# A routed layer whose tiles are written out, with the bias added by VectorE on the way out of PSUM

## The chip, the cores and the metric

The kernel runs on one core of one Trainium2 chip. The metric is device microseconds for one execution of the whole program.

## The reference

The input x is 4 sequences of 2048 tokens of 256 channels. Two layers follow each other, each as x + layernorm(layer(layernorm(x))): a Mamba block, and a routed linear layer. The change touches the second alone:

```
scores = einsum('sp,tp->st', position_code, sign(tile_sigs))   # 2048 positions x 8 experts
idx    = argmax(scores, axis=-1)                               # one expert for each position
y      = W[idx[s]] @ x[b, s] + b[idx[s]]                       # W: 8 x 256 x 256, b: 8 x 256
out    = x + layernorm(y)            # the x at the input of y is layernorm(x)
```

The expert depends on the position alone, so the four sequences of a position share it.

## The kernel before, in words

Everything is float32. The Mamba block takes the kernel until about 1796 us: chunks of 512 tokens, with an order of the steps on each engine that is written out by hand in tables. At its end x after the first layer (x1) lies in HBM as 2048 rows of 4 x 256 values, one row a position.

The routed layer sorts positions by expert. Each expert's positions are padded to multiples of 128, and 23 tiles (NTILE) of 128 positions hold them all; a table gives each tile's rows, and tile_exp each tile's expert. The weights of all experts (w_ffn) and the biases (b_ffn, on one partition) are loaded by SyncE during the last chunk (L485, L486). One tile goes like this, with k its number:

- POOL: set_row(k) copies the tile's 128 row numbers (L642); gather(k) fetches 128 rows x 4 KB by an indirect DMA (L647) into one of 6 buffers gx.
- VectorE and ScalarE: g_stat (L1375) and g_aggregate (L1382, L1384) take mean and variance of each row and sequence, g_root (L825) and g_invert (L1389, L1391) make scale and shift, g_apply (L831) writes the normed rows gn.
- TensorE: transposes(k) (L1082) turn gn, 8 blocks; ScalarE's g_evacuate (L838) copies them from PSUM to gT in two halves.
- TensorE: for each half ("pair") of the tile's four sequences a matmul of a row of ones with the expert's bias (L1094) starts the accumulation in PSUM, and four matmuls (L1098) add gT times the expert's weights. The expert's number comes into a register of TensorE by value_load, once a tile.
- VectorE: o_stat (L1402), two for each half, straight from PSUM; o_aggregate, o_invert as above. ScalarE: o_root (L843), and o_apply (L849), which reads PSUM and writes go, one of 3 buffers.
- VectorE: add_x1 (L1413) adds gx. POOL: scatter(k) writes the four sequences by four indirect DMAs (L656).

The trace prints a buffer by the name of the memory that it reuses: hb is gx and gn, dt is go, xnT is gT, xc is w_ffn, xr is b_ffn, xf the row of ones, y and turn are the PSUM banks; params (eye) are the transposes' identity.

Each engine works through its own list in order and waits on semaphores, so the order of a list is part of the schedule. For tile k in the steady state, before:

- POOL: gather(k+4); wait for add_x1(k); scatter(k), four DMAs; set_row(k+5).
- VectorE: o_invert(k-1); g_stat(k+2), which waits for its gather; g_aggregate(k+2); o_stat(k) 0 and 1; g_invert(k+2); add_x1(k-1); o_stat(k) 2 and 3; o_aggregate(k).
- ScalarE: o_root(k-1); o_apply(k-1); g_root(k+2); g_evacuate(k+1); g_apply(k+2).
- TensorE: value_load; bias and matmuls of half 0; transposes(k+1); bias and matmuls of half 1.

A helper, `tiles`, writes out the first 6 tiles, runs tiles 6 to 17 as a hardware loop of two turns, and writes out the last 5. Four gathers (and the one of POOL's tile 0) are issued before the first scatter.

Of the kernel before, what the change touches and what calls it, by code (L numbers as in the profile page):

```python
# [5 lines left out]
P = 128  # L6
# [7 lines left out]
NM = DM // P  # L14
# [125 lines left out]
def sandwich(nc, x, params_in, in_w, xp_w, dt_w, out_w, ln_w, ln_b, code, sigs, route_in, rows_in, norow_in,  # L140
# [9 lines left out]
    with ExitStack() as ctx:  # L150
# [106 lines left out]
        b_ffn = flat(xr)[0:1, 0:NE * DM].rearrange("p (e o) -> p e o", e=NE)  # L257
        ones_row = flat(xf)[0:1, 0:P]
# [70 lines left out]
        ones_set = sem("ones_set")  # L329
        row_set = sem("row_set")  # L330
        gather_due = sem("gather_due")
        scatter_due = sem("scatter_due")
# [12 lines left out]
        g_mult = sem("g_mult")  # L345
        o_stats = sem("o_stats")
# [54 lines left out]

        def tiles(eng, body):
            for k in range(GB):
                body(k, 0, k, k, NTILE)
            with eng.Fori(1, NTILE // GB) as i:
                for j in range(GB):
                    body(GB * i + j, i, j, NTILE, NTILE)
            for k in range(NTILE // GB * GB, NTILE):
                body(k, k // GB, k % GB, NTILE, NTILE - 1 - k)
# [4 lines left out]
        def _(sp):  # L414
# [48 lines left out]
            for c in range(NCH):  # L463
# [4 lines left out]
                for g in range(G):  # L468
# [26 lines left out]
        def _(pool):  # L495
# [174 lines left out]
            def tile(k, turn_of, i, before, after):  # L670
                if after >= GATHER_AHEAD:
                    gather(k + GATHER_AHEAD, (i + GATHER_AHEAD) % GB)
                scatter(k, i)
                if after > GATHER_AHEAD:
                    ahead = i + GATHER_AHEAD + 1
                    set_row(k + GATHER_AHEAD + 1, turn_of + ahead // GB, ahead % GB)

            tiles(pool, tile)

        @block.scalar  # L680
        def _(act):
# [140 lines left out]
            def g_root(k):  # L822
                act.wait_ge(g_var, k + 1)
# [3 lines left out]
            def g_apply(k, i):  # L827
# [6 lines left out]
            def g_evacuate(k, i):  # L834
# [10 lines left out]
            def o_apply(k, turn_of, i):  # L845
# [7 lines left out]
            act.wait_ge(gathered[0], 16)  # L853
            g_root(0)
            g_apply(0, 0)
            act.wait_ge(gathered[1], 16)
            g_root(1)
            g_apply(1, 1)
            g_evacuate(0, 0)

            def tile(k, turn_of, i, before, after):
                if before > 0:
                    o_root(k - 1)
                    o_apply(k - 1, turn_of - (i == 0), (i - 1) % GB)
                if after > 1:
                    g_root(k + 2)
                if after > 0:
                    g_evacuate(k + 1, i + 1)
                if after > 1:
                    g_apply(k + 2, (i + 2) % GB)  # L870

            tiles(act, tile)
            o_root(NTILE - 1)
            o_apply(NTILE - 1, (NTILE - 1) // GB, (NTILE - 1) % GB)

        @block.tensor
        def _(pe):
# [196 lines left out]
            pe.wait_ge(wf_loaded, 32)  # L1074
            pe.wait_ge(ones_set, 1)

            def transposes(k, i):
                for h in range(NM):
                    pe.wait_ge(g_normed, BATCH * (k + 1))
                    wait(pe, g_evac, NM * (k - 1) + h + 1)  # L1080
                    for b in range(BATCH):
                        last = nc.tensor.transpose(y[h][:, P * b:P * (b + 1)],  # L1082
                                                   gn[i % 2][:, b, P * h:P * (h + 1)], eye[:])
                    last.then_inc(g_turned, 1)

            transposes(0, 0)

            def tile(k, turn_of, i, before, after):
                e = pe.value_load(tile_exp[0:1, bass.ds(k, 1)], min_val=0, max_val=NE - 1)
                pe.wait_ge(g_evac, NM * (k + 1))  # L1090
                wait(pe, o_normed, BATCH * (k - 1))
                for pair in range(2):
                    both = po[i % 2][pair][:, :].rearrange("p (b o) -> p b o", b=2)
                    nc.tensor.matmul(both, ones_row, b_ffn[:, bass.ds(e, 1), :].broadcast_to([1, 2, DM]), start=True,  # L1094
                                     stop=False)
                    for b in (2 * pair, 2 * pair + 1):
                        for h in range(NM):
                            last = nc.tensor.matmul(both[:, b % 2, :], gT[i % 2][:, h, P * b:P * (b + 1)],  # L1098
# [403 lines left out]
```

## Time and profile before

| | us |
|---|---|
| median of 3 runs | 2007.16 (2005.51 to 2007.37) |
| profiled execution: its own time | 2004.51 |
| profiled execution: span of the trace | 2002.7 |
| first gather of the routed layer issued | 1796.22 |
| first scatter of the routed layer issued | 1826.51 |
| last scatter issued | 1997.74 |

Times in rows are microseconds from the span's start. PE is TensorE's matmuls, PEld its weight loads (which overlap them), DVE is VectorE, ACT ScalarE, POOL GpSimd, SPq SyncE's queue. Instructions that only the sequencer handles (waits, semaphores, registers) aren't counted as busy. A row of the timeline merges neighbours of one kind (x4 is four of them), and in brackets stands the idle time of the engine ahead of it, with what ended it. Engines overlap, so a busy share doesn't say what sets the end; the chain of waits does: from the last instruction back to what released it, step by step. "issue" there is time in which nothing that the profile shows was waited for. A float32 matmul appears as two records.

### The profile page before, as it was taken

To read this page: it belongs to the slowest core of one execution; us is meant where nothing else is said; L and a number is where in the kernel's file an instruction comes from. 1 tells how busy PE (TensorE), PEld (TensorE's weight loads), DVE (VectorE), ACT (ScalarE), POOL (GpSimd) and SP (SyncE) were. 2 spreads that over 40 slices of the span, in tenths; PEclk is the share of its full clock that TensorE was granted. 3 is DMA by queue.
4 is the path that set the end of the run, shared out by engine and by line. 5 is a ranking of instruction groups with operands and counts; after the bars stand their busy time and mean duration, and the time that the engine had idled before them with its cause. 6 is when DMAs were issued, how large, how long until landed. Compare 5 with 4: busy or idle time off the path is not lost. (4 is left out here: it accounts for less than half of the span.)

```text
span 2002.7 us, 33722 instructions
## 1 busy us (share of the span) xinstructions
PE 1892.9 (95%) x11880; PEld 1443.3 (72%) x11881; DVE 1751.0 (87%) x2521; ACT 1761.5 (88%) x2880; POOL 1678.4 (84%) x945
## 2 busy tenths in 40 slices
PE   7889999999999999999999999999999998958996
PEld 4567778787777777777778787777777777745654
DVE  5888999999989999999999999989899998866675
ACT  2998999999999999999999999999999998846665
POOL 0598797989898998989898989898998989773766
PEclk9999999999999999999999999999999999988999
DMA  2111111121112111021212111211121110322231
GB/s 75 58 49 43 49 39 42 48 68 45 65 48 67 47 59 57 30 86 33 80 38 75 38 65 43 70 48 65 48 65 37 40 62 32 127 69 68 96 103 50
DMA packets 75844, 116.52 MB, mean 58 GB/s; under 512 B 12901, under 2 KB 38001, under 8 KB 75393
## 3 DMA queue, kind: packets, MB, share of 16 engines
q1 hardware_dynamic: 67442, 97.61, 15.6%
q0 software_dynamic: 8240, 16.81, 2.6%
q8 instruction: 94, 1.54, 0.3%
q14 instruction: 68, 0.56, 0.1%
HBM read 100.72 MB, written 20.99 MB: 61 GB/s over the span
## 5 line engine op out<-in xcount | busy, mean ns | idle before, releaser
L573 POOL TENSOR_TENSOR hb<-hb,cc 128x2048 f32<-128x2048 f32 x255 | 1161.1, 4556 | 57.6 <-DVE hb L1184 37.0
L1184 DVE TENSOR_TENSOR_SCAN hb<-dA,state,bx 128x512 f32<-128x512 f32 x768 | 946.8, 1265 | 68.4 <-PE bx L958 66.5
L734 ACT ACTIVATE dA<-dt,neg_a 128x512 f32<-128x512 f32 x1024 | 732.3, 715 | 40.7 <-DVE hb L1184 37.7
L746 ACT ACTIVATE v<-uT,bT 128x512 f32<-128x512 f32 x1020 | 726.5, 712 | 0.0
L958 PEld LDWEIGHTS bx<-params,v 128*128 128x128 f32 x4096 | 479.7, 141 | 291.3 <-issue 152.9
L958 PE MATMUL bx<-params,v 128*128 128x128 f32 x4096 | 622.1, 276 | 37.5 <-ACT v L746 20.2
L974 PE MATMUL y<-params,hb 128*128 128x128 f32 x4080 | 591.6, 274 | 7.7 <-POOL hb L573 7.6
L974 PEld LDWEIGHTS y<-params,hb 128*128 128x128 f32 x4080 | 475.6, 142 | 10.4 <-POOL hb L573 9.7
L1184 DVE TENSOR_TENSOR_SCAN hb<-dA,bx 128x512 f32<-128x512 f32 x256 | 301.2, 1207 | 39.0 <-PE bx L958 38.3
L907 PE MATMUL turn<-xr,conv_diag 128*128 128x512 f32 x384 | 187.0, 598 | 3.7 <-DVE xc L1139 3.7
L656 POOL DMA_INDIRECT out<-dt,row x92 | 92.4, 1005 | 59.9 <-DVE dt L1413 34.7
L902 PE MATMUL turn<-xnT,w_in 128*128 128x512 f32 x256 | 128.6, 612 | 0.9 <-DVE xnT L1151 0.9
L926 PE MATMUL turn<-xnT,w_in 128*128 128x512 f32 x256 | 128.5, 594 | 0.0
L938 PE MATMUL turn<-w_out,yg 128*128 128x256 f32 x480 | 123.5, 380 | 0.0
L566 POOL COPY state<-hb 128x4 f32<-128x4 f32 x192 | 36.5, 190 | 101.7 <-DVE hb L1184 100.5
L907 PEld LDWEIGHTS turn<-xr,conv_diag 128*128 128x128 f32 x384 | 63.9, 192 | 39.2 <-issue 33.9
L938 PEld LDWEIGHTS turn<-w_out,yg 128*128 128x128 f32 x480 | 81.8, 190 | 6.1
L691 ACT ACTIVATE xc<-turn,cb_half 128x512 f32<-128x512 f32 x64 | 43.7, 682 | 38.8 <-DVE turn L1134 37.8
L537 POOL TENSOR_TENSOR spt<-dt,xc 128x512 f32<-128x512 f32 x60 | 75.6, 1284 | 0.0
L531 POOL TENSOR_TENSOR dt<-dt,spt 128x512 f32<-128x512 f32 x60 | 74.7, 1282 | 0.0
L965 PE MATMUL y<-skip_diag,xc 128*128 128x128 f32 x512 | 68.0, 276 | 0.0
L965 PEld LDWEIGHTS y<-skip_diag,xc 128*128 128x128 f32 x512 | 62.2, 192 | 0.5 <-DVE yg L1173 0.3
(171 smaller groups left out, 2118.5 us busy)
## 6 DMA issues: line engine op xcount, KB each, us to landing
cc<-c_scratch SPq DMA_DIRECT2D x256, 256.0 KB, 3.2
xf<-in_x SPq DMA_DIRECT2D x17, 512.0 KB, 3.6
xb<-in_x SPq DMA_DIRECT2D x15, 512.0 KB, 4.8
x_rows<-ob SPq DMA_DIRECT2D x15, 512.0 KB, 3.2
xc<-in_ffn_w SPq DMA_DIRECT2D x1, 2048.0 KB
out<-dt,row POOLq DMA_INDIRECT x92, 2.4
w_in<-in_in_w SPq DMA_DIRECT2D x1, 1024.0 KB, 6.9
w_out<-in_out_w SPq DMA_DIRECT2D x1, 512.0 KB, 5.6
```

The lines of the kernel that those rows point to most:

```text
L573: nc.gpsimd.tensor_tensor(hb[:, g % HB], hb[:, g % HB], cc[:, j % NCC:j % NCC + 1, :].broadcast_to([P, ND, T]), ALU.mult).then_inc(hc_done, 1)
L656: nc.gpsimd.indirect_dma_start(out=out_rows, out_offset=bass.IndirectOffsetOnAxis(ap=row[i][:], axis=0), in_=go[i % 3][:, DM * b:DM * (b + ...
L734: nc.scalar.activation(dA[:, unit % NDA, :], dt[c % 2][:, d, :], ACT.Exp, scale=neg_a[:, d, g:g + 1]).then_inc(da_done, 1)
L746: nc.scalar.activation(v[j % NV][:, m, :], uT[:, m, :], ACT.Copy, scale=bT[k % 2][:, m, s:s + 1]).then_inc(v_done, 1)
L902: last = nc.tensor.matmul(dst[:], w_in[:, i, P * d:P * (d + 1)], xnT[k % NX][:, i, :], start=(i == 0), stop=end)
L907: last = nc.tensor.matmul(dst[:], conv_diag[:, d, i, :], xr[:, d, i + 1:i + 1 + T], start=(i == 0), stop=end)
L926: last = nc.tensor.matmul(dst[:], w_in[:, i, col:col + P], xnT[k % NX][:, i, :], start=(i == 0), stop=end)
L938: nc.tensor.matmul(o, yg[:, b, P * m:P * (m + 1)], w_out[:, b, :], start=(b == 0), stop=False)
L958: last = nc.tensor.transpose(bx[unit % 2][:, P * m:P * (m + 1)], v[j % NV][:, m, P * d:P * (d + 1)], eye[:])
L965: last = nc.tensor.matmul(y[m][:, P * d:P * (d + 1)], xc[c % 2][:, d, P * m:P * (m + 1)], skip_diag[:, d, :], start=(d == 0), stop=False)
L974: last = nc.tensor.matmul(y[m][:, P * d:P * (d + 1)], hb[:, g % HB, d, P * m:P * (m + 1)], eye[:], start=False, stop=(n == UNITS - 1), is_ ...
L1184: nc.vector.tensor_tensor_scan(hb[:, g % HB, n % ND, :], dA[:, unit % NDA, :], bx[unit % 2][:], state[:, n:n + 1] if c % PER else 0.0, ALU ...
```

## The change

- The bias matmuls go (L1094, and with them the row of ones). b_ffn is loaded to all 128 partitions instead of one, with a semaphore of its own.
- VectorE adds the bias as it takes a half out of PSUM (o_bias) and writes the sum to go. The expert's number for that is loaded into a register of VectorE, once for each half. o_stat and o_apply then read go instead of PSUM.
- TensorE loads its register once for each half too; it does both halves and then transposes(k+1), which wait for gn sequence by sequence. The wait of TensorE for a free PSUM bank is now on o_bias.
- VectorE's order: g_stat ahead of o_invert; the whole output of the tile (two halves) ahead of add_x1.
- ScalarE's order: g_root ahead of o_apply.
- POOL: set_row(k+5) between the second and the third DMA of scatter(k); a counter step ahead of the scatters goes.
- All 23 tiles are written out on every engine. The start's special steps become turns -2 and -1 of the same list.
- The wait for a free go buffer moves from ScalarE's o_apply to VectorE's o_bias.

```diff
-        b_ffn = flat(xr)[0:1, 0:NE * DM].rearrange("p (e o) -> p e o", e=NE)
-        ones_row = flat(xf)[0:1, 0:P]
+        b_ffn = flat(xr)[:, 0:NE * DM].rearrange("p (e o) -> p e o", e=NE)
...
-                        sp.dma_start(b_ffn, ffn_b).then_inc(wf_loaded, 16)
+                        sp.dma_start(b_ffn, ffn_b.broadcast_to([P, NE, DM])).then_inc(bf_loaded, 16)
...
-            def scatter(k, i):
-                pool.wait_ge(o_done, k + 1)
-                pool.sem_inc(scatter_due, 1)
-                for b in range(BATCH):
+            def scatter(k, i, batches):
+                for b in batches:
...
-                if after >= GATHER_AHEAD:
-                    gather(k + GATHER_AHEAD, (i + GATHER_AHEAD) % GB)
-                scatter(k, i)
-                if after > GATHER_AHEAD:
-                    ahead = i + GATHER_AHEAD + 1
-                    set_row(k + GATHER_AHEAD + 1, turn_of + ahead // GB, ahead % GB)
-
-            tiles(pool, tile)
+            for k in range(NTILE):
+                if k + GATHER_AHEAD < NTILE:
+                    gather(k + GATHER_AHEAD, (k + GATHER_AHEAD) % GB)
+                pool.wait_ge(o_done, k + 1)
+                scatter(k, k % GB, range(0, 2))
+                ahead = k + GATHER_AHEAD + 1
+                if ahead < NTILE:
+                    set_row(ahead, ahead // GB, ahead % GB)
+                scatter(k, k % GB, range(2, BATCH))
...
                 act.wait_ge(o_shifted, k + 1)
-                wait(act, scattered[(i - 3) % GB], 16 * BATCH * (turn_of + (i >= 3)))
                 for b in range(BATCH):
-                    nc.scalar.activation(go[i % 3][:, DM * b:DM * (b + 1)],
-                                         po[i % 2][b // 2][:, DM * (b % 2):DM * (b % 2 + 1)], ACT.Identity,
+                    nc.scalar.activation(go[i % 3][:, DM * b:DM * (b + 1)], go[i % 3][:, DM * b:DM * (b + 1)], ACT.Identity,
                                          bias=o_shift[:, b:b + 1], scale=o_rs[:, b:b + 1]).then_inc(o_normed, 1)
...
+            for k in range(-2, NTILE + 1):
+                if 0 <= k - 1 < NTILE:
                     o_root(k - 1)
+                if 0 <= k + 2 < NTILE:
                     g_root(k + 2)
+                if 0 <= k - 1 < NTILE:
+                    o_apply(k - 1)
+                if 0 <= k + 1 < NTILE:
+                    g_evacuate(k + 1)
+                if 0 <= k + 2 < NTILE:
+                    g_apply(k + 2)
...
+            def mult(k, pair):
+                both = po[k % 2][pair][:, :].rearrange("p (b o) -> p b o", b=2)
+                e = pe.value_load(tile_exp[0:1, k:k + 1], min_val=0, max_val=NE - 1)
+                if pair == 0:
+                    pe.wait_ge(g_evac, NM * (k + 1))
+                wait(pe, biased, 2 * (k - 2) + pair + 1)
+                for b in (2 * pair, 2 * pair + 1):
+                    for h in range(NM):
+                        last = nc.tensor.matmul(both[:, b % 2, :], gT[k % 2][:, h, P * b:P * (b + 1)],
+                                                w_ffn[:, bass.ds(e, 1), h, :], start=(h == 0), stop=(h == NM - 1))
+                last.then_inc(g_mult, 1)
+
+            for k in range(-1, NTILE):
+                if 0 <= k < NTILE:
+                    mult(k, 0)
+                if 0 <= k < NTILE:
+                    mult(k, 1)
+                if 0 <= k + 1 < NTILE:
+                    transposes(k + 1)
...
+            def o_bias(k, turn_of, i, pair):
+
+                e = dve.value_load(tile_exp[0:1, k:k + 1], min_val=0, max_val=NE - 1)
+                dve.wait_ge(g_mult, 2 * k + pair + 1)
+                wait(dve, scattered[(i - 3) % GB], 16 * BATCH * (turn_of + (i >= 3)))
+                nc.vector.tensor_tensor(by_batch(go[i % 3])[:, 2 * pair:2 * pair + 2, :],
+                                        po[i % 2][pair][:, :].rearrange("p (b o) -> p b o", b=2),
+                                        b_ffn[:, bass.ds(e, 1), :].broadcast_to([P, 2, DM]), ALU.add).then_inc(biased, 1)
+
             def o_stat(k, i, b):
                 wait(dve, o_aggr, BATCH * k)
-                dve.wait_ge(g_mult, 2 * k + b // 2 + 1)
-                nc.vector.bn_stats(o_stat_sb[:, b, :],
-                                   po[i % 2][b // 2][:, DM * (b % 2):DM * (b % 2 + 1)]).then_inc(o_stats, 1)
+                dve.wait_ge(biased, 2 * k + b // 2 + 1)
+                nc.vector.bn_stats(o_stat_sb[:, b, :], go[i % 3][:, DM * b:DM * (b + 1)]).then_inc(o_stats, 1)
+
+            def o_half(k, pair):
+                o_bias(k, k // GB, k % GB, pair)
+                o_stat(k, k % GB, 2 * pair)
+                o_stat(k, k % GB, 2 * pair + 1)
...
+            for k in range(-2, NTILE + 1):
+                if 0 <= k + 2 < NTILE:
+                    g_stat(k + 2)
+                if 0 <= k - 1 < NTILE:
                     o_invert(k - 1)
+                if 0 <= k + 2 < NTILE:
                     g_aggregate(k + 2)
+                if 0 <= k < NTILE:
+                    o_half(k, 0)
+                if 0 <= k + 2 < NTILE:
+                    g_invert(k + 2)
+                if 0 <= k < NTILE:
+                    o_half(k, 1)
+                if 0 <= k - 1 < NTILE:
+                    add_x1(k - 1)
+                if 0 <= k < NTILE:
+                    o_aggregate(k)
```

## Rows read from the trace of the kernel before

**Rows 1.** Busy time by stretch: start:end, length, busy us (count) by engine, granted clock, DMA share, GB/s
```profile
1827.00:1970.00 143.00, 133.74 (x513) 86.75 (x513) 102.49 (x421) 95.81 (x217) 99.94 (x108) 0.94 0.29 93
```

**Rows 2.** Timeline of POOL: start, us, line, operation, idle before and its releaser
```profile
1826.51 1.03 POOL L656 DMA_INDIRECT out<-dt,row  x1 [23.93 <-DVE dt L1413]
...
1843.01 1.02 POOL L656 DMA_INDIRECT out<-dt,row  x1 [1.26 <-DVE dt L1413]
...
1970.24 1.01 POOL L656 DMA_INDIRECT out<-dt,row  x1 [0.30 <-issue]
...
1993.76 0.98 POOL L656 DMA_INDIRECT out<-dt,row  x1 [1.09 <-DVE dt L1413]
```

**Rows 3.** Chain that ended last, one turn of the routed loop: start, us, what
```profile
1849.38 4.71 DMA hb<-x_rows,row
...
1858.41 0.77 issue
1859.18 1.01 POOL out L656
...
1865.08 0.66 POOL hb L647
```

**Rows 4.** Timeline of DVE in the same turn, columns as in rows 2
```profile
1854.11 1.41 DVE L1375 BATCH_NORM_STATS2 stats<-hb 128x6 f32<-128x256 f32 x4 [1.71 <-DMA hb<-x_rows,row]
1855.70 0.38 DVE L1382 BATCH_NORM_AGGREGATE mv<-stats 128x2 f32<-128x6 f32 x4 [0.19 <-DVE stats L1375]
...
1856.19 0.76 DVE L1402 BATCH_NORM_STATS2 stats<-turn 128x6 f32<-128x256 f32 x2
1856.87 0.16 DVE L1389 RECIPROCAL rstd<-state 128x4 f32<-128x4 f32 x1
...
1857.14 1.22 DVE L1413 TENSOR_TENSOR dt<-dt,hb 128x1024 f32<-128x1024 f32 x1
```

**Rows 5.** Groups by shape, end stage: form and count, then busy us, mean ns, idle before
```profile
L1314 DVE TENSOR_TENSOR yg<-turn,zs 128x512 f32<-128x512 f32 x4 | 2.6, 676 | 2.5 <-issue 2.5
```

**Rows 6.** Landing of the gathers: timelines of POOL and DVE, then the DMA issues
```profile
1889.81 1.06 POOL L647 DMA_INDIRECT hb<-x_rows,row  x1 [0.82 <-POOL row L642]
...
1893.12 1.41 DVE L1375 BATCH_NORM_STATS2 stats<-hb 128x6 f32<-128x256 f32 x4 [0.87 <-DMA hb<-x_rows,row]
...
hb<-x_rows,row POOLq DMA_INDIRECT x23, 4.5
```

**Rows 7.** DVE's sequencer in the chain (end stage); timeline of PE without gathers
```profile
1779.89 0.08 issue
1779.97 0.02 DVEq L1118
...
1979.47 1.99 PE L1098 MATMUL turn<-xc,xnT 128*128 x8
1981.39 1.12 PE L1094 MATMUL y<-xr,xf 1*128 x2
```

**Rows 8.** Timeline of PE, low clock; its granted clock (fourth column); the evacuations
```profile
1805.95 1.94 PE L1082 MATMUL y<-params,hb 128*128 128x128 f32 x8 [21.46 <-ACT hb L831]
...
1811.69 3.73 PE L1098 MATMUL y<-xc,xnT 128*128 x8
...
1881.46 1.12 PE L1094 MATMUL turn<-xr,xf 1*128 x2 [1.39 <-ACT xnT L838]
...
1884.00:1886.00 2.00, 2.00 (x9) 0.50 0.27 94
...
L838 ACT COPY xnT<-y 128x512 f32<-128x512 f32 x42 | 22.4, 586 | 0.1
```

**Rows 9.** The bias load: SyncE's timeline, DMA from 1726 to 1730, POOL's timeline
```profile
1724.79 0.33 SPq L486 DMA_DIRECT2D xr<-in_ffn_b  x1
...
DMA packets 140, 1.32 MB, mean 329 GB/s; under 512 B 14, under 2 KB 14, under 8 KB 65
...
1746.94 4.56 POOL L573 TENSOR_TENSOR hb<-hb,cc 128x2048 f32<-128x2048 f32 x1 [1.81 <-DVE hb L1184]
```

More of the change, by code:

```diff
@@ L400, in nth @@
             return END_ORDER.index((i, m)) + 1
[L402 to L409, printed above, removed]
         block = ctx.enter_context(nc.Block())
@@ L825, in g_root, with g_apply @@
                 nc.scalar.activation(g_std[:], g_mv[:, :, 1], ACT.Sqrt).then_inc(g_rooted, 1)
-            def g_apply(k, i):
+            def g_apply(k):
+                i = k % GB
                 act.wait_ge(g_shifted, k + 1)
@@ L832, in g_apply, with g_evacuate @@
                                          bias=g_shift[:, b:b + 1], scale=g_rs[:, b:b + 1]).then_inc(g_normed, 1)
-            def g_evacuate(k, i):
+            def g_evacuate(k):
+                i = k % GB
                 for h in range(NM):
@@ L843, in o_root, with o_apply @@
                 nc.scalar.activation(o_std[:], o_mv[:, :, 1], ACT.Sqrt).then_inc(o_rooted, 1)
-            def o_apply(k, turn_of, i):
+            def o_apply(k):
+                i = k % GB
                 act.wait_ge(o_shifted, k + 1)
-                wait(act, scattered[(i - 3) % GB], 16 * BATCH * (turn_of + (i >= 3)))
                 for b in range(BATCH):
-                    nc.scalar.activation(go[i % 3][:, DM * b:DM * (b + 1)],
-                                         po[i % 2][b // 2][:, DM * (b % 2):DM * (b % 2 + 1)], ACT.Identity,
+                    nc.scalar.activation(go[i % 3][:, DM * b:DM * (b + 1)], go[i % 3][:, DM * b:DM * (b + 1)], ACT.Identity,
                                          bias=o_shift[:, b:b + 1], scale=o_rs[:, b:b + 1]).then_inc(o_normed, 1)
[L853 to L862, printed above, removed]
+            for k in range(-2, NTILE + 1):
+                if 0 <= k - 1 < NTILE:
                     o_root(k - 1)
-                    o_apply(k - 1, turn_of - (i == 0), (i - 1) % GB)
-                if after > 1:
+                if 0 <= k + 2 < NTILE:
                     g_root(k + 2)
[L867 to L874, printed above, removed]
+                if 0 <= k - 1 < NTILE:
[4 more added lines that the diff above has]
+                    g_apply(k + 2)
         @block.tensor
@@ L1082, in transposes @@
                         last = nc.tensor.transpose(y[h][:, P * b:P * (b + 1)],
-                                                   gn[i % 2][:, b, P * h:P * (h + 1)], eye[:])
+                                                   gn[k % 2][:, b, P * h:P * (h + 1)], eye[:])
                     last.then_inc(g_turned, 1)
[L1086 to L1098, printed above, removed]
-                                                    w_ffn[:, bass.ds(e, 1), h, :], start=False,
-                                                    stop=(b % 2 == 1 and h == NM - 1))
-                    last.then_inc(g_mult, 1)
-                    if pair == 0 and after > 0:
-                        transposes(k + 1, i + 1)
@@ L1105, in _ @@
-            tiles(pe, tile)
+            def mult(k, pair):
[9 more added lines that the diff above has]
+                last.then_inc(g_mult, 1)
@@ L1366, in _, with g_stat @@
             end_invert2(NT - 1)
[L1368 to L1371 removed]
+            dve.wait_ge(bf_loaded, 16)
+            def g_stat(k):
+                turn_of, i = k // GB, k % GB
                 dve.wait_ge(gathered[i], 16 * (turn_of + 1))
@@ L1409, in o_invert, with add_x1 @@
                 invert(k, o_mv, o_rs, o_std, o_shift, o_rooted, o_normed, o_rstd, o_shifted)
-            def add_x1(k, i):
+            def add_x1(k):
+                i = k % GB
                 dve.wait_ge(o_normed, BATCH * (k + 1))
                 nc.vector.tensor_tensor(go[i % 3], go[i % 3], gx[i], ALU.add).then_inc(o_done, 1)
-            for k in range(2):
-                g_stat(k, 0, k)
-                g_aggregate(k)
-                g_invert(k)
-            def tile(k, turn_of, i, before, after):
-                if before > 0:
+            for k in range(-2, NTILE + 1):
+                if 0 <= k + 2 < NTILE:
+                    g_stat(k + 2)
+                if 0 <= k - 1 < NTILE:
                     o_invert(k - 1)
-                if after > 1:
-                    g_stat(k + 2, turn_of + (i + 2) // GB, (i + 2) % GB)
+                if 0 <= k + 2 < NTILE:
                     g_aggregate(k + 2)
-                o_stat(k, i, 0)
-                o_stat(k, i, 1)
-                if after > 1:
+                if 0 <= k < NTILE:
+                    o_half(k, 0)
+                if 0 <= k + 2 < NTILE:
                     g_invert(k + 2)
-                if before > 0:
-                    add_x1(k - 1, (i - 1) % GB)
-                o_stat(k, i, 2)
-                o_stat(k, i, 3)
-                o_aggregate(k)
-            tiles(dve, tile)
-            o_invert(NTILE - 1)
-            add_x1(NTILE - 1, (NTILE - 1) % GB)
+                if 0 <= k < NTILE:
[4 more added lines that the diff above has]
+                    o_aggregate(k)
 def _position_code():
```

18 lines of the change are left out of this document (8 added, 10 removed).

## The prediction

> **What bounds the kernel now.** I read the stretches first. The change only touches the routed layer, which starts near 1796 us. In its steady part TensorE is busy 133.7 of 143 us, VectorE 102.5 and POOL 99.9 [rows 1], so by shares TensorE is the bound, and taking its bias matmuls away looks like a gain. POOL's timeline says how fast tiles really go. The first scatter of tile 0 starts at 1826.51, that of tile 18 at 1970.24: 143.73 us for 18 tiles, 7.99 each, in which one gather is issued per tile. The last four tiles, which gather nothing, take only 23.5 us (to 1993.76). Here and there POOL waits about 1.2 us for add_x1 [rows 2].
>
> The chain of waits shows what closes the loop [rows 3, 4]. A gather is issued at 1849.38, and VectorE's g_stat waits for it until 1854.11, 4.73 us. Because VectorE works in order, add_x1 of an older tile stands behind that g_stat: from its start to the end of add_x1 at 1858.36 are 4.25 us. POOL then starts the scatter that add_x1 released at 1859.18 (0.82), and the gather after the four scatters and set_row at 1865.08 (5.90). That gather is the second after the one we began with: gather(k+3) holds g_stat(k+3), add_x1(k), scatter(k), gather(k+5). So 15.70 us pay for two tiles. Measured are 143.73 / 9 = 15.97 for two. The loop passes VectorE, POOL and one landing; TensorE isn't in it.
>
> **The change, part by part.** VectorE's order in the loop. Until now o_invert came ahead of g_stat, and between g_stat and add_x1 stood g_aggregate, two output statistics and g_invert. Now o_invert stands behind g_stat (0.27, from 1856.87 to 1857.14), and both halves of the tile's output stand ahead of add_x1: two bias adds, and two more statistics (0.76) [rows 4]. A bias add reads PSUM and SBUF and writes 512 columns; L1314 does exactly that in 0.68 [rows 5], so 1.35 for two. Each half's statistics wait for their add on the same engine: one step of the sequencer, 0.08 + 0.02 [rows 7], 0.20 for two. The 0.19 between g_stat and its aggregation is now filled by o_invert [rows 4]. Sum: 0.27 + 1.35 + 0.76 + 0.20 - 0.19 = +2.39 per two tiles.
>
> The value loads. Each half reads the tile's expert from SBUF into a register of VectorE and works out an address. No row of before shows one on VectorE. Below, it could be free. Above: TensorE had one per tile, yet a tile's first matmul starts at 1981.39 as the 1.99 us of the tile before end at 1981.46 [rows 7]; a load is hidden by 2 us of queued work, so it costs under 2.0. A step that only the sequencer makes takes 0.10 [rows 7]; I take five such steps for a load with its addresses, 0.5 each, 1.0 per two tiles, since in the loop the instruction ahead of it lasts 0.2 and hides little. The bounds are 0 and 4.0. The Trainium skill ("DMA: Bandwidth & Descriptors", Latency and other measured facts) gives a tensor load a floor of about 600 ns; by that, an estimate, the total below would be 2 us larger.
>
> POOL. Set_row goes between the scatters, so the gather no longer waits 0.82 for it [rows 6], but the 0.30 that separate DMA issues [rows 2]: -0.52 per two tiles. The scatter's counter step goes too; I put nothing on it. The number of POOL's DMAs is unchanged.
>
> The landing stays at 4.5 (median) [rows 6]: same bytes, same queue, same place behind four scatters.
>
> TensorE. It loses two bias matmuls (1.12 each [rows 7]), and transposes(k+1) move behind both halves. Nothing covers g_evacuate(k+1) any more, so its loop becomes two halves (1.99 each), transposes and an evacuation, some 6.5 us at the high clock, under the pace below: free as long as the clock holds. On ScalarE g_root now stands ahead of o_apply and waits for g_aggregate, but o_apply then still ends before the second bias add. Its source in SBUF instead of PSUM is that of g_apply: nothing. Scatter buffers are now awaited by the bias add; tile k-3's scatters are over a whole loop old then.
>
> Written-out tiles. No gap at the loop's ends stands in the chain; nothing either way.
>
> The bias load grows from 8 KB to 1 MB and is issued at 1724.79 behind the weights on SP's queue; at 329 GB/s that is 3.2 us more ahead of the next broadcast of C. POOL's products then wait for VectorE, not for C [rows 9], and C is loaded three steps early: hidden. Without that cover it costs 3 us.
>
> Start and tail. At the start TensorE loses a bias matmul from its chain and VectorE gains the adds and loads: 0, with 2 us to either side. In the tail, tile 19 still has its g_stat and pays VectorE's longer list once, 2.4; later tiles trade TensorE's bias matmuls for VectorE's adds: 0.
>
> Sum: 2.39 + 1.0 - 0.52 = 2.87 per two tiles, nine times 25.8, and the tail 2.4: +28.2. The profiled execution took 2004.51, 2.65 below the median of 2007.16. The sum gives 2032.7 against the profile, 2035.4 against the median: I say 2035, 1.4% slower. The pace goes from 7.99 to 9.4 us per tile.
>
> **The rivals.** (1) TensorE's clock becomes the bound. After TensorE had stood 1.39 us, before 1881.46, the granted clock was 0.50 in the stretch from 1884; at that level a half takes 3.73 and the transposes 1.94 [rows 8]. At my pace TensorE stands some 4 us per tile. If the clock stays at 1.2 GHz, the loop of two halves, transposes and one uncovered evacuation (0.59 [rows 8]) is 3.73 + 3.73 + 1.94 + 0.59 = 10.0 per tile: 18 x (10.0 - 7.99) + 2.4 = +38.6, 2046. Against it: a TensorE that works 10 us of 10 gets the high clock back, as it did after every such dip, and then falls out of the bound. The Trainium skill ("TensorE: Matmul & The Clock Gate", Part 1) says the same of the gate: throttled is the default state, and activity releases it. By that rule, the removal of the bias matmuls would make TensorE slower and not faster; the rows show such dips, but short ones.
>
> (2) The value loads cost well over my half microsecond. Every 0.1 adds 2 us in all; at 1.0 to 2.0 the time is 2045 to 2065. For it: nothing hides them. Against: nothing of before shows such a step on VectorE.
>
> (3) Faster: the gather stops deciding, and VectorE's own list does. With loads of 0.1 that list is 4.25 + 2.39 + 0.2 and o_aggregate's 0.49, 7.3 per tile: 18 x (7.3 - 7.99) + 2.4 = -10, 1997. This decides once a gather lands in less than about 1.6 us, where two lists (14.6) outlast the loop (13.0 and the landing). The shortest landing among the rows is 3.31 (1889.81 to 1893.12 [rows 6]), so it has little behind it.
>
> (4) About the same: loads that cost nothing, and landings nearer to 3.3 as the gather starts right behind the scatters. The loop then grows by 2.39 - 0.52 - 1.4 = 0.5 per two tiles; with the tail +6.6, 2014, and with a cheaper start inside 0.2%.
>
> **How the numbers follow.** The forecast has a chance of 0.68: value loads of 0.2 to 1.0, so 2029 to 2045. TensorE's clock has 0.12, dear value loads 0.10, about the same 0.05, faster 0.05. The range 2014 to 2052 takes in the forecast's bounds, the clock case, the free loads with early landings at the low end, and loads up to 1.35 at the high end; outside are the faster case, most of "the same" and dearer loads. A measurement of this kernel tells 0.2%, 4 us, from no change. Faster by more: 0.05, rival 3. Within it: 0.05, rival 4. Slower: 0.90, the forecast, the clock and the dear loads.
>
> **What would show it.** Right: the first scatters of tiles 0 and 18 lie 165 to 175 us apart, VectorE's g_stat still waits for the gather in every second tile, and between its start and the end of add_x1 stand some 7.6 us in place of 4.25; the scatter waits for add_x1; POOL goes from the last scatter to the gather in 0.3; TensorE stands for 3 to 4 us per tile. The value load would show as idle time of VectorE ahead of each bias add that no other engine ends. Clock rival: a granted clock near 0.5 for most of the stretch, and bias adds that wait for TensorE. Wrong: a pace under 8 us per tile; add_x1 that ends less than 5 us after g_stat's start; VectorE that never waits for a gather; or a main stage, before 1796, that changed its length, for which I see no cause.

## The result, and the profile after

The changed kernel takes 2024.36 us (median of 4 runs, 2023.54 to 2026.91) against 2007.26 for the kernel before (4 runs): a ratio of 1.0088, with a 95% interval of 1.0071 to 1.0106. It is 0.9% slower. The profiled execution took 2025.09, its span is 2023.3, 20.6 longer than that of before. One execution of the experiment bias_pe_old_pe_order ran at a mean granted clock of 0.64 in place of 0.98 and took 2829 us; its interval leaves that one out, and its median would be 2022.9 without it.

Where the 20.6 us lie is read from POOL's timeline, the first scatter of tiles 0, 18 and 22 (columns as in rows 2):

```profile
1825.60 1.03 POOL L644 DMA_INDIRECT out<-dt,row  x1 [22.19 <-DVE dt L1406]
...
1988.17 1.01 POOL L644 DMA_INDIRECT out<-dt,row  x1 [2.16 <-DVE dt L1406]
...
2014.45 0.99 POOL L644 DMA_INDIRECT out<-dt,row  x1 [0.30 <-issue]
```

Tile 0 comes 0.9 earlier than before [rows 2]. From tile 0 to 18 are 162.57 us, 9.03 a tile, against 143.73 and 7.99: +18.8. From tile 18 to 22 are 26.28 against 23.52: +2.8. So -0.9 + 18.8 + 2.8 = 20.7: the change costs what it costs in the steady part of the routed layer.

One turn of the loop, in the chain of waits (start, us, what; answers to [rows 3]) and then in VectorE's timeline (answers to [rows 4]):

```profile
1875.42 4.31 DMA hb<-x_rows,row
...
1888.19 0.27 issue
...
1893.72 3.79 DMA hb<-x_rows,row
```

```profile
1879.76 1.41 DVE L1354 BATCH_NORM_STATS2 stats<-hb 128x6 f32<-128x256 f32 x4
...
1881.27 0.16 DVE L1370 SCALAR_TENSOR_TENSOR state<-mv,rstd 128x4 f32<-128x4 f32 x1
...
1881.84 0.17 DVE L1363 TENSOR_SCALAR mv<-mv 128x4 f32<-128x4 f32 x1
1883.02 0.69 DVE L1383 TENSOR_TENSOR dt<-y,xr 128x512 f32<-128x512 f32 x1 [1.01 <-PE y L1074]
1883.81 0.75 DVE L1390 BATCH_NORM_STATS2 stats<-dt 128x6 f32<-128x256 f32 x2
...
1885.51 0.69 DVE L1383 TENSOR_TENSOR dt<-y,xr 128x512 f32<-128x512 f32 x1 [0.67 <-issue]
1886.30 0.75 DVE L1390 BATCH_NORM_STATS2 stats<-dt 128x6 f32<-128x256 f32 x2
1886.97 1.21 DVE L1406 TENSOR_TENSOR dt<-dt,hb 128x1024 f32<-128x1024 f32 x1
```

The same loop closes as before: gather issued at 1875.42, g_stat at 1879.76, end of add_x1 at 1888.18, scatter at 1888.46, next gather but one at 1893.72; 18.30 us for two tiles in place of 15.70. Between g_stat and the end of add_x1 now stand 8.42 us instead of 4.25: o_invert, two bias additions (L1383), two more statistics, and ahead of the second addition 0.67 us that no engine ended. That is the value load with its address, which the timeline doesn't count as busy (load_early below moves it away).

The waits between tile 0's and tile 18's scatters (who waited for whom: us in total, times, longest) and the busy time of that stretch (columns as in rows 1) say how much room there is beside the loop:

```profile
PE y L1074 <- ACT xnT L830: 32.6, 9, 5.1
...
PE turn L1074 <- ACT xnT L830: 27.8, 9, 6.2
...
DVE dt L1383 <- issue: 22.7, 33, 1.0
...
DVE stats L1354 <- DMA hb<-x_rows,row: 7.0, 9, 1.9
...
DVE dt L1383 <- PE y L1074: 1.6, 2, 1.0
DVE dt L1383 <- PE turn L1074: 0.7, 1, 0.7
```

```profile
1826.00:1988.00 162.00, 101.62 (x435) 83.70 (x434) 123.55 (x448) 95.35 (x216) 93.75 (x108) 0.86 0.26 82
```

TensorE stands 60.4 us, 3.4 a tile, waiting for the evacuations, and its granted clock fell to 0.86 from 0.94 [rows 1]; but VectorE waited for it only 2.3 us. And the loop is hardly open any more: VectorE waited for gathers 7.0 us in 18 tiles (9 times), where the kernel before waited 20.5 us (16 times, from 1826 to 1970). Its own list, in order and without any wait for a gather, is thus about (162.6 - 7.0) / 18 = 8.6 us a tile, just under the loop's 9.03. That second limit is what the experiments had to show.

### The profile page after: what moved, and what is told of

The parts are those of the page before. It is cut to its first block and busy times, and to the rows that moved or that the text cites. A ratio compares the mean times of both kernels' runs of the same rounds, so it can differ in the third digit from the quotient of the medians.

```text
span 2023.3 us, 33682 instructions
## 1 busy us (share of the span) xinstructions
PE 1854.2 (92%) x11788; PEld 1440.8 (71%) x11788; DVE 1779.4 (88%) x2566; ACT 1761.8 (87%) x2880; POOL 1672.0 (83%) x945
## 5 line engine op out<-in xcount | busy, mean ns | idle before, releaser
L1074 PE MATMUL y<-xc,xnT 128*128 x192 | 60.3, 483 | 37.8 <-ACT xnT L830 37.8
L1074 PEld LDWEIGHTS y<-xc,xnT 128*128 128x128 f32 x192 | 46.7, 249 | 49.6 <-issue 40.7
L1074 PE MATMUL turn<-xc,xnT 128*128 x176 | 48.1, 435 | 30.8 <-ACT xnT L830 30.8
```

The source lines that it names most:

```text
L1074: last = nc.tensor.matmul(both[:, b % 2, :], gT[k % 2][:, h, P * b:P * (b + 1)], w_ffn[:, bass.ds(e, 1), h, :], start=(h == 0), stop=(h == ...
```

## The experiments

All medians, in us; the interval is that of the ratio to the kernel before, in runs on one chip together. The runs lie on several chips; the kernel before took 2006.2 to 2007.3 beside them, so a difference of 1 or 2 us between medians says little. "Tiles 0 to 18" is the distance of their first scatters in the profile.

| run | median | ratio, 95% | tiles 0 to 18 |
|---|---|---|---|
| before | 2007.3 | 1 | 143.7 |
| changed | 2024.4 | 1.0071 to 1.0106 | 162.6 |
| load_early | 2005.7 | 0.9987 to 1.0005 | 146.8 |
| add_early | 2005.1 | 0.9985 to 1.0003 | 144.8 |
| ahead5 | 2015.3 | 1.0030 to 1.0056 | 153.3 |
| pool_part (on before) | 1992.9 | 0.9917 to 0.9944 | 128.0 |
| counter_back | 2030.0 | 1.0095 to 1.0125 | 165.3 |
| pool_ahead5 (on before) | 1986.1 | 0.9882 to 0.9911 | 123.8 |
| bias_on_pe | 2060.4 | 1.0230 to 1.0270 | 183.2 |
| load_add_early | 2003.2 | 0.9973 to 0.9990 | 142.5 |
| pe_order | 2025.0 | 1.0080 to 1.0111 | 162.3 |
| bias_pe_old_pe_order | 2023.2 | 1.0076 to 1.0107 | 156.2 |
| load_early_ahead5 | 1986.0 | 0.9887 to 0.9918 | 127.8 |
| old_orders | 2016.8 | 1.0040 to 1.0067 | 155.0 |

**What a value load costs: load_early.**

```diff
             def o_bias(k, turn_of, i, pair):
-                e = dve.value_load(tile_exp[0:1, k:k + 1], min_val=0, max_val=NE - 1)
+                e = expert[k]
...
                     g_stat(k + 2)
+                if 0 <= k < NTILE:
+                    expert[k] = dve.value_load(tile_exp[0:1, k:k + 1], min_val=0, max_val=NE - 1)
```

> The changed kernel with one load of the expert's number per tile, placed right behind the statistics of the token tile, used by both halves. Theory: the two value loads stand uncovered on VectorE between g_stat and add_x1, about 0.65 us each, so the stretch from g_stat to add_x1 falls from 8.4 to about 7.0 us, the turn of two tiles from 18.1 to about 16.7, and the time from 2024 to 2010 to 2013. Rival, TensorE at its low clock sets the pace: no change, 2024. Rival, a value load costs only when it is on a short instruction's heels and moves its cost elsewhere: 2020 or more.

Measured: 2005.7, 18.7 less than the changed kernel (15.8 of it between tiles 0 and 18) and more than expected. VectorE's timeline in one turn:

```profile
1873.43 1.41 DVE L1354 BATCH_NORM_STATS2 stats<-hb 128x6 f32<-128x256 f32 x4 [1.39 <-DMA hb<-x_rows,row]
1874.75 0.16 DVE L1368 RECIPROCAL rstd<-state 128x4 f32<-128x4 f32 x1
...
1875.51 0.17 DVE L1363 TENSOR_SCALAR mv<-mv 128x4 f32<-128x4 f32 x1
1875.70 0.69 DVE L1388 TENSOR_TENSOR dt<-y,xr 128x512 f32<-128x512 f32 x1
...
1877.36 0.16 DVE L1370 SCALAR_TENSOR_TENSOR state<-mv,rstd 128x4 f32<-128x4 f32 x1
1877.44 0.69 DVE L1388 TENSOR_TENSOR dt<-y,xr 128x512 f32<-128x512 f32 x1
...
1878.90 1.21 DVE L1411 TENSOR_TENSOR dt<-dt,hb 128x1024 f32<-128x1024 f32 x1
```

From g_stat to the end of add_x1 are 6.68 us instead of 8.42. The second addition now starts as L1370 ends, where it stood 0.67 behind it; the first stands 0.02 behind L1363 where the usual gap was 0.65. The load itself, behind 1.41 us of statistics, shows nowhere: L1368 follows them at once. With the overlaps that is 0.63 and 0.75, 1.38 for the two; the other 0.36 of the difference is the first addition's wait for TensorE in the turn shown of the changed kernel (1.01 in place of 0.65). So a load that nothing covers costs about 0.7 us, and the same load costs nothing behind long work. The loop is open again in this kernel: between 1826 and 1988 us VectorE waits 16.7 us for gathers (13 times), against 7.0 in the changed one.

**The place of add_x1: add_early.** In the loop over tiles `add_x1(k - 1)` moves ahead of `o_half(k, 1)`, where it stood before.

```diff
-                    o_half(k, 1)
-                if 0 <= k - 1 < NTILE:
-                    add_x1(k - 1)
+                    add_x1(k - 1)
+                if 0 <= k < NTILE:
+                    o_half(k, 1)
```

> The changed kernel with add_x1 of the tile before put back ahead of the second half of the routed layer. If the loop from gather to scatter to gather alone decides, the turn of two tiles falls by the second half's work, about 2.2 us, nine times: 2004. If VectorE's own list, about 8.8 us a tile, stands right behind the loop's 9.03, only 0.2 to 0.25 us a tile is to be had: about 2020. Rival, TensorE sets the pace: no change.

Measured: 2005.1. The figure is that of "the loop alone decides", but not its reason: no wait for a gather is left in the stretch, so VectorE's list sets the pace, and it had become shorter, 8.05 us a tile, because the second value load now hides behind add_x1. The waits of VectorE above 0.2 us, without those for its own statistics:

```profile
DVE dt L1383 <- issue: 12.6, 20, 0.9
...
DVE dt L1383 <- PE y L1074: 0.9, 1, 0.9
DVE rstd L1368 <- ACT state L835: 0.5, 2, 0.3
```

20 uncovered loads stand there where the changed kernel had 33 in a stretch with fewer tiles. My figure of 8.8 for the list as a fixed quantity was wrong: a list in order has gaps, and the order sets them.

**The loop taken away: ahead5.** Gathers go five tiles ahead with eight row-number buffers, so a loop turn spans three tiles.

```diff
-GATHER_AHEAD = 4
+GATHER_AHEAD = 5
...
-        row = [sb(f"row{i}", [P, 1], I32) for i in range(GB)]
+        row = [sb(f"row{i}", [P, 1], I32) for i in range(8)]
...
-                wait(pool, scattered[i], 16 * BATCH * turn_of)
+                if k >= 8:
+                    pool.wait_ge(scattered[(k - 8) % GB], 16 * BATCH * ((k - 8) // GB + 1))
```

> The changed kernel with the gathers five tiles ahead instead of four and eight row-number buffers, so that one turn of the loop covers three tiles. The loop from scatter to gather no longer binds. Theory: VectorE's own list of about 8.8 us a tile does, so 18 tiles win 0.2 us each: about 2020, and the waits of g_stat for gathers (7.0 us now) go. Rival, the loop alone sets the pace: the time of the kernel before or less, 2000 to 2007.

Measured: 2015.3, 9 us less than the changed kernel and 8 to 9 more than the one before. All waits of VectorE above 0.2 us between 1826 and 1988:

```profile
DVE dt L1384 <- issue: 19.4, 29, 1.0
DVE dt L1384 <- PE y L1075: 6.2, 9, 1.0
DVE rstd L1369 <- ACT state L836: 0.3, 1, 0.3
```

No gather is waited for, and a tile takes 153.28 / 18 = 8.52 us: that is VectorE's own list, somewhat shorter than the 8.8 of the expectation and longer than the 7.99 of the kernel before. (The nine waits put down to TensorE are 0.69 in the mean, hardly more than the 0.67 of the value loads ahead of the other additions.) So of the 18.8 us in the steady part some 9.5 are the list's, and the loop adds 9.3 to them.

**Both together: load_add_early**, the edits of the first two runs.

> The changed kernel with both mends together: one value load per tile behind g_stat, and add_x1 of the tile before ahead of the second half. Theory: with the loop made short by both (about 14.5 us per two tiles), VectorE's own list decides: 8.05 us a tile with add_x1 early, less the 0.3 us that the value load still stood uncovered, about 7.7: 6 us less than with add_x1 early alone, 1997 to 2000. Rival, something else holds a tile at 8.0 to 8.15 us in both single mends (TensorE's clock): no change, 2005.

Measured: 2003.2, 7.92 us a tile, 3 more than expected and 2 us less than add_early, a difference that the two intervals don't separate. The mend has a price that I had not seen: add_x1, now early, waits for o_apply.

```profile
DVE dt L1411 <- ACT dt L841: 9.1, 20, 0.6
```

0.46 us a tile went from the loads to that wait.

**Load early and gathers five ahead: load_early_ahead5**, the edits of the first and third runs, add_x1 left late.

> The changed kernel with one value load per tile behind g_stat, and the gathers five tiles ahead. Theory: with the loop of the gathers out of the way VectorE's list alone sets the pace; it took 8.5 us a tile with two uncovered value loads, so without them about 7.2 to 7.3: tiles 0 to 18 in about 131 us instead of 162.6, 1988 to 1993. Rival, TensorE at its lower clock holds a tile at 7.8 us or more: 2000 or more.

Measured: 1986.0, 2 us below what was expected. In the stretch from 1826 to 1950 us this is the only row of VectorE's waits:

```profile
DVE dt L1389 <- issue: 0.4, 1, 0.4
```

A tile takes 7.10 us, and VectorE waits for no other engine. TensorE still waits 36.8 us for evacuations in that stretch, so its clock isn't what holds the kernel. The changed kernel with these two small edits is 1.0% faster than the kernel before.

**POOL's part alone: pool_part**, on the kernel before.

```diff
-            def scatter(k, i):
-                pool.wait_ge(o_done, k + 1)
-                pool.sem_inc(scatter_due, 1)
-                for b in range(BATCH):
+            def scatter(k, i, batches):
+                for b in batches:
...
+                pool.wait_ge(o_done, k + 1)
+                scatter(k, k % GB, range(0, 2))
+                ahead = k + GATHER_AHEAD + 1
+                if ahead < NTILE:
+                    set_row(ahead, ahead // GB, ahead % GB)
+                scatter(k, k % GB, range(2, BATCH))
```

POOL's tiles are written out as well, in place of the hardware loop.

> The kernel before with POOL's part of the change alone: the row numbers of the next tile copied between the two halves of the scatter, and the counter step ahead of the scatter gone. Theory: both lie on the loop, 0.52 us for the copy and 0.5 for the counter step per turn of two tiles, nine turns: 9 us less, about 1998. Rival, the counter step lies beside the wait and costs nothing (as the prediction had it): the copy alone, 4.7 us less, 2002.5. Rival, POOL is off the path: 2007.

Measured: 1992.9, 13.6 less than the kernel before on that chip: more than the 9 of both pieces on the loop. One tile in POOL's timeline:

```profile
1870.01 1.01 POOL L654 DMA_INDIRECT out<-dt,row  x1 [1.15 <-DVE dt L1411]
...
1872.30 0.21 POOL L642 COPY row<-tile_row 128x1 int32<-128x1 int32 x1
1872.68 0.99 POOL L654 DMA_INDIRECT out<-dt,row  x1 [0.17 <-POOL row L642]
...
1875.26 1.04 POOL L647 DMA_INDIRECT hb<-x_rows,row  x1 [0.31 <-issue]
```

From scatter to gather are 5.25 us instead of 5.90 [rows 3], and add_x1 to scatter fell to 0.27 as in the changed kernel. What I had not counted is that POOL's own list nearly bound the kernel before. Between 1826 and 1970 us the kernel before has this row of waits:

```profile
POOL out L656 <- DVE dt L1413: 32.6, 8, 23.9
```

and the kernel with POOL's part alone this one:

```profile
POOL out L654 <- DVE dt L1411: 37.9, 18, 23.9
```

Before, only 8 of the 18 tiles in that stretch waited for add_x1; in the other ten POOL came late by itself. With POOL's part 18 of the 21 tiles there wait. POOL's copies and gathers also got shorter, from 29.2 us to 24.2 in 18 tiles; how the 13.6 us divide among that, the copy's place and the counter isn't shown.

**The counter step in the changed kernel: counter_back.**

```diff
             def scatter(k, i, batches):
+                if 0 in batches:
+                    pool.sem_inc(scatter_due, 1)
```

> The changed kernel with the counter step ahead of each tile's first scatter put back on POOL. Theory: it stands between add_x1's end and the scatter (0.82 us before, 0.27 after) and so on the loop, which decides by about 0.5 us a tile over VectorE's list: 0.5 us per turn of two tiles, nine turns, 4.5 us slower than the changed kernel, about 2029. Rival, as the prediction had it: the step lies beside the wait and costs nothing, 2024.

Measured: 2030.0, 5.6 more than the changed kernel by the medians and 4.4 by the ratios (expected 4.5 or 0), though the two intervals overlap. The scatter starts 0.82 us after add_x1's end again (1884.24 to 1885.06):

```profile
1883.03 1.21 DVE L1409 TENSOR_TENSOR dt<-dt,hb 128x1024 f32<-128x1024 f32 x1
```

```profile
1885.06 1.01 POOL L647 DMA_INDIRECT out<-dt,row  x1 [3.62 <-DVE dt L1409]
```

It is one step of the sequencer between a wait and a DMA, and costs 0.55 us. Tiles 0 to 18 take 2.8 us more, 0.3 a turn of two tiles: the loop decides in the changed kernel by little, so not every turn passes the 0.55 on. Most of the rest of the difference in the profiles lies ahead of the layer, where the first gather came at 1799.60 instead of 1797.04, and doesn't belong to the step.

**POOL's part and five ahead, on the kernel before: pool_ahead5.** The edits of pool_part and ahead5.

> The kernel before with POOL's part of the change and the gathers five tiles ahead, eight row-number buffers. With POOL's part alone a tile takes 7.11 us and g_stat still waits 6.4 us for gathers in the stage. Theory: those waits go and TensorE's work of about 7 us a tile binds at once, 2 to 6 us less than with POOL's part alone: 1987 to 1991. Rival, the loop of the gathers still decides throughout: 10 us less or more, 1983 or below.

Measured: 1986.1. Busy time from 1826 to 1954 us:

```profile
1826.00:1954.00 128.00, 128.00 (x526) 82.67 (x526) 106.12 (x430) 99.16 (x225) 99.53 (x108) 1.00 0.31 101
```

TensorE fills every microsecond at the full clock, 6.88 a tile with its bias matmuls. In the kernel before, the gathers' loop and POOL's list went slower than that. With gathers five ahead this kernel, whose bias is on TensorE, takes the same time as load_early_ahead5, whose bias is on VectorE (1986.1 and 1986.0). So the 1.0% can be had without moving the bias at all.

**The bias back on TensorE, in the new order: bias_on_pe.** VectorE's bias additions and loads go, and statistics and o_apply read PSUM again.

```diff
-                wait(pe, biased, 2 * (k - 2) + pair + 1)
+                wait(pe, o_normed, BATCH * (k - 2) + 2 * pair + 2)
+                nc.tensor.matmul(both, ones_row, b_ffn[:, bass.ds(e, 1), :].broadcast_to([1, 2, DM]), start=True,
+                                 stop=False)
...
-                o_bias(k, k // GB, k % GB, pair)
```

> The changed kernel in its new order of steps, with the bias back on TensorE (a matmul of a row of ones with the bias row opens each half; no value loads and no bias additions on VectorE, statistics and the last normalization read PSUM). Theory: the bias on VectorE is what costs, about 2.7 us a tile between g_stat and add_x1: the turn of two tiles falls from 18.1 to about 15.4, 24 us less than the changed kernel, about 2000. Rival, the new order costs by itself: 2010 or more.

Measured: 2060.4, 36 more than the changed kernel where 24 less was expected; the rival's 2010 or more holds, far on its upper side. The chain of waits here is TensorE and one evacuation, all the way:

```profile
1879.79 0.60 ACT xnT L830
...
1880.52 1.12 PE turn L1075 x2
1881.64 3.44 PE turn L1079 x8
1885.08 1.17 PE turn L1075 x2
1886.25 1.93 PE turn L1079 x8
```

With the bias matmuls in it, two halves, transposes and an evacuation that nothing covers take 10.2 us a tile, partly at the low clock (a half is 3.44 here and 1.93 there; the granted clock from 1826 to 1988 is 0.74). This is the clock rival of the prediction, in a kernel in which TensorE has no slack.

**TensorE's order undone: pe_order**, in the changed kernel, and then **bias_pe_old_pe_order**, the same edit on top of bias_on_pe.

```diff
                     mult(k, 0)
-                if 0 <= k < NTILE:
-                    mult(k, 1)
                 if 0 <= k + 1 < NTILE:
                     transposes(k + 1)
+                if 0 <= k < NTILE:
+                    mult(k, 1)
```

> The changed kernel with TensorE's steps in the order of before: the transposes of the next tile between the two halves of a tile. Theory: TensorE stands about 3 us a tile and VectorE waits for it 2.3 us in the whole stage, so the order on TensorE decides nothing as long as the bias is on VectorE: within 3 us of the changed kernel, 2021 to 2027. Rival, the transposes behind both halves hold the pace through the eviction that follows them and the lower clock: 2015 or less.

Measured: 2025.0. With the bias on VectorE, TensorE's order is worth nothing that can be measured, as the 3.4 us of slack a tile said.

> The changed kernel with the bias back on TensorE as in the earlier run (2060) and TensorE's steps in the order of before as well; what stays of the change is POOL's part and the new order on ScalarE and VectorE. Theory: with the bias on TensorE its list decides, and the transposes behind both halves are what made the earlier run slow (the chain there is TensorE at clock 0.74, plus the eviction of the transposes, 0.7 us a tile, that nothing covers); with the transposes between the halves again the time is that of POOL's part alone or a few us from it, 1988 to 2000. Rival, the new order on VectorE and ScalarE is what cost there: 2020 or more.

Measured: 2023.2. The edit gives 37 us back, so TensorE's order did matter in bias_on_pe, but the theory's 1988 to 2000 is missed by 23: the new order on VectorE and ScalarE costs as well, and the rival was right. The chain of waits shows the way it goes:

```profile
1885.69 3.08 DMA hb<-x_rows,row
...
1891.08 0.02 ACT state L815
...
1892.09 1.01 ACT dt L842 x2
1893.11 0.97 ACT xnT L830 x2
...
1894.21 1.11 PE y L1075 x2
1895.32 3.35 PE y L1079 x8
```

The gather lands, g_stat and g_aggregate follow; ScalarE's g_root (L815) waits for them, and behind it on ScalarE stand o_apply (L842) and the evacuation (L830) that TensorE needs. The new order ties TensorE to the gather's landing; with the bias on TensorE it then stands 16.9 us for evacuations in some 18 tiles, where pool_part has 1.8.

**The old orders with the bias on VectorE: old_orders.** In the changed kernel, o_invert goes ahead of g_stat, add_x1 ahead of the second half, o_apply ahead of g_root, and the transposes between the halves.

```diff
+                    o_apply(k - 1)
+                if 0 <= k + 2 < NTILE:
                     g_root(k + 2)
-                    o_apply(k - 1)
...
+                    o_invert(k - 1)
+                if 0 <= k + 2 < NTILE:
                     g_stat(k + 2)
-                    o_invert(k - 1)
```

> The bias on VectorE and POOL's part, with the order of steps of before on VectorE, ScalarE and TensorE. Theory: the second value load hides behind add_x1 and the loop is short again, so VectorE's list decides, with one uncovered value load and the wait of o_invert for ScalarE's root (0.27 us) in it: 8.2 to 8.4 us a tile, 2007 to 2012, against 1993 for POOL's part alone. So the bias costs 14 to 19 us and the new order 12 to 17. Rival, the new order alone is what costs: 2000 or less.

Measured: 2016.8, 7.6 less than the changed kernel and 23.9 more than POOL's part alone; 5 us above what was expected. VectorE waits for no gather. The two rows that the new order had filled are these, from 1826 to 1954 us:

```profile
DVE rstd L1368 <- ACT state L835: 4.1, 15, 0.3
DVE mv L1361 <- DVE stats L1354: 2.6, 15, 0.2
```

0.27 and 0.17 a tile, and the list is 8.61 a tile against 8.05 in add_early, whose order differs by that on VectorE; the remaining 0.12 isn't traced.

Together the runs with POOL's part in them make a table of medians:

| bias on | order of VectorE, ScalarE | order of TensorE | us |
|---|---|---|---|
| TensorE | old | old | 1992.9 |
| TensorE | new | old | 2023.2 |
| TensorE | new | new | 2060.4 |
| VectorE | old | old | 2016.8 |
| VectorE | new | old | 2025.0 |
| VectorE | new | new | 2024.4 |
| VectorE | new, add_x1 early | new | 2005.1 |

No part has a price of its own. Moving the bias to VectorE costs 24 us in the old orders, 2 with only TensorE's order old (within the intervals), and gains 36 in the new ones. Along one path, from the kernel before: POOL's part -14, the bias on VectorE +24, the new orders +8, of which the late add_x1 is +19 and all else in them -12. The 1992.9 is the kernel before with POOL's part, which has a hardware loop on the other three engines; every other row of the table has their tiles written out, and no run undoes that alone. In pool_part no wait of VectorE is of the kind that no engine ended, and in old_orders such waits stand ahead of the bias additions (8.4 us, 19 of them, from 1826 to 1988) but for one of 0.2; so the hardware loop left no mark on VectorE.

## Why the prediction was right, and where its sum was off

**The loop.** That gather, g_stat, add_x1 and scatter set the pace, not TensorE, held: the same loop closes in the changed kernel, g_stat waits for its gather 9 times in 18, and with the gathers one tile further ahead those waits and 9 us go (ahead5), while TensorE's order changes nothing (pe_order). The sign is shown, and that the loop decides in the changed kernel; but the loop is only half of the reason, since VectorE's list alone, without the loop, is slower than the kernel before by about as much (9.5 of the 18.8 us). The size was not: the loop's turn was to grow by 2.87 us and grew by 2.09 in the mean (15.97 to 18.06); tiles 0 to 18 lie 162.6 apart, below the 165 to 175 that I named.

**VectorE's list in the loop.** 7.64 us were to stand from g_stat to the end of add_x1; 8.42 do. The additions (0.69, predicted 0.68) and statistics (0.75, predicted 0.76) were sized well. The value loads were not: "I take five such steps for a load with its addresses, 0.5 each" measured 0.63 and 0.75 (load_early). The Trainium skill ("DMA: Bandwidth & Descriptors", Latency and other measured facts) gives a tensor load a floor of about 600 ns; the uncovered loads here agree with it, and the loads behind long work cost nothing. The rest of the difference is a wait of 0.36 for TensorE in the turn shown.

**POOL.** "The scatter's counter step goes too; I put nothing on it" is the step that failed most: between add_x1 and the scatter it was worth 0.55 us (0.82 to 0.27), and putting it back lengthens tiles 0 to 18 by 2.8 us (counter_back). The moved set_row gave 0.64 (5.90 to 5.26) where I had 0.52.

**The landing** was to stay; in the turns shown it went from 4.73 to 4.34. The four terms of the turn shown, +4.17 - 0.55 - 0.64 - 0.39 = +2.59, meet the 2.60 from 15.70 to 18.30. The mean grew by 0.5 less. A likely reason, not measured turn by turn: before, POOL's own list was late in ten scatters of 18 and made the mean turn longer than the loop in it.

**The rivals.** VectorE's own list as the bound (rival 3) was sized at 7.3 us a tile with loads of 0.1, and only for that case. load_early_ahead5, where the loads cost nothing and the gather is out of the way, measures 7.10, so the list was added up well; but with the loads of my own forecast it is 7.3 - 0.2 + 1.0 = 8.1, and with the loads as they are 8.52 (ahead5). I had not put the two together: a list longer than the 7.99 of before stood right behind the loop, so that "the gather stops deciding" comes to 2015 by itself, not to 1997. The range of 2014 to 2052 holds 2015 as well, so the time alone can't tell the loop from the list, and it was luck that the list, left out of the forecast, lay just under the loop. The clock rival was right that TensorE would fall to its low level at times (0.86 in the stretch; 16 matmul records at 1840.86 took 6.63 and at 1849.18 3.72) and wrong that it would decide: VectorE waited 2.3 us for TensorE. The Trainium skill ("TensorE: Matmul & The Clock Gate", Part 1) has throttled as the default state. What the prediction drew from that, that removing the bias matmuls slows TensorE, the runs bear out only in part: the granted clock in the steady part went from 0.99 to 0.89 with the old orders (pool_part, old_orders), stayed at 0.88 with only TensorE's order old (bias_pe_old_pe_order, pe_order), and rose from 0.74 to 0.86 with the new ones (bias_on_pe, changed). Dear value loads: 0.7 each, under that rival's 1.0.

**Start and tail.** The tail grew by 2.8 us (2.4 predicted), the start by nothing (0.9 less). The 1 MB bias load left no trace that can be told from the spread of the stage before: the first gather is issued at 1797.04, 0.8 later than before, and over all runs between 1793.70 and 1799.60.

## What to carry to other kernels

Before moving work off the engine with the highest busy share, follow the chain: the share said TensorE, the loop ran through VectorE and POOL, and the same move of the bias costs 24 us or gains 36 depending on what else sets the pace. The best two kernels have the bias on different engines and take the same 1986. Sum an engine's list in order with its loads and waits, not its busy instructions alone, since the list stands ready as the next bound (8.5 us a tile behind a loop of 9.0, POOL's list behind the loop of before). Small steps of the sequencer count when they stand on the loop: a counter of 0.55 and two loads of 0.7 a turn. A load is cheap to move behind long work, and together with gathers one tile further ahead that turned 2024 into 1986.

## What the runs showed of the hardware that I had not expected

- A load of a register from SBUF on VectorE costs 0.65 us or so behind a short instruction (0.16 to 0.2), 0.18 behind 0.75 us of statistics and nothing behind 1.2 to 1.4 us of work. In the changed kernel's tail, where no g_invert stands ahead of the second half:

```profile
1999.91 0.69 DVE L1383 TENSOR_TENSOR dt<-turn,xr 128x512 f32<-128x512 f32 x1 [0.19 <-issue]
```

- A semaphore step on POOL between a wait and an indirect DMA costs 0.55 us (0.82 with it, 0.27 without).
- TensorE's clock was low after some short stands and not after others. In bias_on_pe TensorE stood 0.81 us ahead of 1880.52, the granted clock from 1882 to 1884 was 0.50, and the half took 3.44 us. In the changed kernel it stood 0.81 us ahead of 1849.18, and from 1849 to 1853 the clock was 1.00. In pool_ahead5, where it never stood, the clock was 1.00 throughout the stretch.
